# First tile of a gated minLSTM kernel: another order of loads, splits, turns and first half products

## The chip, the cores and the metric

The kernel runs on one core of one Trainium2 chip. The metric is the device time of one execution in microseconds (us); lower is better. Runs are given as their median.

## The reference, cut to what matters

`x` is 8192 tokens of 512 features, all float32. The tokens are normalised (`xn`), and four products of `xn` with 512x256 weights give the gates z and the candidates h~, fast and slow. A scan along the tokens and a second gate follow; beside them runs a small feed-forward network:

```python
xn = layernorm(x)
z  = sigmoid(concat(xn @ W_zf, xn @ W_zs) + b_z)
ht = concat(xn @ W_hf, xn @ W_hs) + b_h
h[t] = (1 - z[t]) * h[t-1] + z[t] * ht[t]
out = x + sigmoid(h @ W_g + b_g) * h + relu(xn @ Ws1)**2 @ Ws2
```

A routed part is added only where its probability is truncated to something other than zero; the kernel proves by a bound that it is not needed, and the branch is not taken.

## The kernel before, in words

The work goes in 16 tiles of 512 tokens. Features lie on the partitions, in four chunks (c = 0 to 3) of 128. Every float32 operand is split into a high part (rounded, by ScalarE) and a low part (the rest, by VectorE), and each product is the sum of three matmuls per chunk of the contraction (`three`, L772 to L779): 12 matmuls for a product of 512 contraction features. A weight is therefore usable only after `split_hi` on ScalarE (L361) and `split_lo` on VectorE (L520), in that order.

A tile has 18 products, numbered by unit: u = 2c is z of chunk c, u = 2c + 1 is h of chunk c (so z0 is unit 0, h0 unit 1, z1 unit 2, h1 unit 3, z2 unit 4), then two of the feed-forward network, then gate and output products. Units go to six PSUM banks in turn. TensorE announces each finished unit in `products_done`.

VectorE does for each chunk of a tile: `zh` = (product + bias) * z (L575), then the scan (L588). In chunk 0 the four statistics of the next tile (`ln_stats`, L459) stand between zh and the scan, and mean/variance (L469, L471) behind the scan. In the first tile the low parts of the weights of the next chunk stand at the head of each chunk: at c = 0 those of z1 and h1, at c = 1 those of z2 and h2, and so on. All this is an order written out by hand, and each engine works in its order.

The first tile comes in by a path of its own. x arrives as four blocks of 128 tokens (`x_tok[:, s, :]`). For each block s VectorE takes the statistics (`x0_stats`, L498 to L502), GpSimd the power for the standard deviation (L336), VectorE normalises (`x0_apply`, L506), TensorE turns the block by four transposes into bank pj[s + 1] (L896), ScalarE copies the bank to `xT_hi` (`x0T_hi_part`, L370), and VectorE writes `xT_lo` (`x0T_lo_part`, L514). Between the turns TensorE runs fillers (`keep_busy`, transposes of the identity into a bank that nobody reads, L785). After block 3's `xT_lo` VectorE turns the biases (L717), GpSimd spreads them (L341) and makes `neg_bz` (L344), which ScalarE needs for its first sigmoid pair (L395, L396).

The loads go out on two queues, SP's and ScalarE's: blocks 0 and 1 of x on SP, 2 and 3 on ScalarE, then z's and h's weights, half of each on either queue, 128 KB a load. ScalarE's split of a weight of z or h waits for all eight loads of its kind. SP then waits until all four blocks are normalised (`xn_ready`, L272) and issues tile 1's x, w1, W_g, w2 and more. TensorE's first product is z0 on the first 256 tokens, then h0 on them, then both on the other 256 (L810 to L820).

Of the kernel before, what the change touches and what calls it, by code (L numbers as in the profile page):

```python
# [12 lines left out]
P = 128  # L13
TOK = 512
SB = TOK // P
# [3 lines left out]
def minlstm_gated_moe_kernel(  # L19
# [26 lines left out]
    K = D // P  # L46
# [19 lines left out]
    with ctx:  # L66
# [104 lines left out]
        def pj_bank(u):  # L171
            return pj[u % NPJ]
# [32 lines left out]
        def columns(w, k, m):  # L205

            return w[:, k, m * P:(m + 1) * P]
# [32 lines left out]
        @block.sync  # L240
        def _(sp):
            def load_quad(t):
                for q in range(NQ):
                    sp.dma_start(x_q[q * Q:(q + 1) * Q, :, :], x_quad[q, :, bass.ts(t, G), :]).then_inc(xq_loaded, 16)

            def move_xn(t):

                sp.wait_ge(xn_ready, SB * t + SB)
                sp.wait_ge(xT_ready, K * t)
                xn_by_group = xn_q[:, :, :].rearrange("p (s i) j -> p s i j", i=NQ)  # L250
                for q in range(NQ):
                    for i in range(NQ):
                        sp.dma_start(xn_by_group[q * Q:(q + 1) * Q, :, i, :],
                                     x_tok[i * Q:(i + 1) * Q, :, q * P:(q + 1) * P]).then_inc(xn_moved, 16)

            def load_tok(t):
                sp.wait_ge(xn_moved, 16 * NQ * NQ * (t - 1))
                sp.dma_start(x_tok[:, :, :], x_v[:, bass.ts(t, SB), :]).then_inc(x_loaded, 16)

            def store(t):  # L260
                sp.wait_ge(y_ready, K * t + K)
                for q in range(NQ):
                    sp.dma_start(out_quad[q, :, bass.ts(t, G), :],
                                 y[q * Q:(q + 1) * Q, :, :]).then_inc(y_stored, 16)

            for s in range(2):
                sp.dma_start(x_tok[:, s, :], x_v[:, s, :]).then_inc(x0_loaded[s], 16)
            load_rows(sp, wz_in[:, :, 0:DF], w_zf, w_loaded["z"], (0, 1))
            load_rows(sp, wz_in[:, :, DF:D], w_zs, w_loaded["z"], (0, 1))
            load_rows(sp, wh_in[:, :, 0:DF], w_hf, w_loaded["h"], (0, 1))  # L270
            load_rows(sp, wh_in[:, :, DF:D], w_hs, w_loaded["h"], (0, 1))
            sp.wait_ge(xn_ready, SB)  # L272
            sp.dma_start(x_tok[:, :, :], x_v[:, SB:2 * SB, :]).then_inc(x_loaded, 16)
            load_rows(sp, w1_in, w_s1, w_loaded["w1"])
            load_rows(sp, wg_in, w_g, w_loaded["g"])
            sp.dma_start(w2_in, w_s2.rearrange("(k p) f -> p k f", p=P)).then_inc(w_loaded["w2"], 16)
            sp.dma_start(wr_in[:, :, :], w_r.rearrange("(k p) e -> p k e", p=P)).then_inc(w_loaded["r"], 16)
            load_quad(0)
            move_xn(1)
            load_tok(2)  # L280
            with sp.Fori(1, NT - 2) as t:
                store(t - 1)
                load_quad(t)
                move_xn(t + 1)
                load_tok(t + 2)
            store(NT - 3)
            load_quad(NT - 2)
            move_xn(NT - 1)
            store(NT - 2)
            load_quad(NT - 1)  # L290
            for half in range(2):
                sp.wait_ge(y_ready, K * (NT - 1) + K + half)
                g = half_groups(half)
                for q in range(2):
                    sp.dma_start(out_quad[q, :, (NT - 1) * G:NT * G, :][:, g, :],
                                 y[q * Q:(q + 1) * Q, g, :]).then_inc(y_stored, 16)
            sp.wait_ge(flag_ready, 1)
            routed = sp.value_load(flag[0:1, 0:1])
            sp.wait_ge(y_stored, 16 * NQ * (NT + 1))
            with sp.If(routed > 0):  # L300
                with sp.Fori(0, NT) as t:
                    sp.wait_ge(y_stored, t * 16 + 16 * NQ * (NT + 1))
                    sp.dma_start(x_tok[:, :, :], x_v[:, bass.ts(t, SB), :]).then_inc(fb_loaded, 16)
                    sp.dma_start(fb_y, out_v[:, bass.ts(t, SB), :]).then_inc(fb_loaded, 16)
                    with sp.Fori(0, NE) as e:
                        sp.wait_ge(fb_y_done, (t * NE + e) * SB + 1)
                        sp.dma_start(fb_w1, w_e1[bass.ds(e, 1), :, :].rearrange("a (k p) f -> p (a k) f", p=P)).then_inc(fb_w_loaded, 16)
                        sp.dma_start(fb_w2, w_e2[bass.ds(e, 1), :, :].rearrange("a (k p) f -> p (a k) f", p=P)).then_inc(fb_w_loaded, 16)
                    sp.wait_ge(fb_y_added, (t + 1) * (NE * SB) + 1)
                    sp.dma_start(out_v[:, bass.ts(t, SB), :], fb_y).then_inc(y_stored, 16)  # L310
                sp.wait_ge(y_stored, 16 * NQ * (NT + 1) + 16 * NT)
# [36 lines left out]

        @block.scalar
        def _(act):  # L350
            for s in range(2, SB):
                act.dma_start(x_tok[:, s, :], x_v[:, s, :]).then_inc(x0_loaded[s], 16)
            load_rows(act, wz_in[:, :, 0:DF], w_zf, w_loaded["z"], (2, 3))
            load_rows(act, wz_in[:, :, DF:D], w_zs, w_loaded["z"], (2, 3))
            load_rows(act, wh_in[:, :, 0:DF], w_hf, w_loaded["h"], (2, 3))
            load_rows(act, wh_in[:, :, DF:D], w_hs, w_loaded["h"], (2, 3))
            act.preload_act_table(ACT.Sigmoid)
            def split_hi(n, m, loads=NQ):
                full, hi, _ = W_IN[n]
# [15 lines left out]
                act.activation(hidT_hi[:, f, :], hid[:, f, :], ACT.Copy).then_inc(hid_hi_ready, 1)  # L375

            x0T_hi_part(0)
            x0T_hi_part(1)
            split_hi("z", 0, loads=2 * NQ)
            x0T_hi_part(2)  # L380
            split_hi("h", 0, loads=2 * NQ)
            x0T_hi_part(3)
            split_hi("z", 1, loads=2 * NQ)
            split_hi("h", 1, loads=2 * NQ)

            def one_tile(t, parity, last=False):
# [66 lines left out]
        def _(dve):  # L453
# [40 lines left out]
                                  ALU.subtract).then_inc(xT_lo_ready, 1)  # L494

            def x0_stats(s):
                dve.wait_ge(x0_loaded[s], 16)
                dve.bn_stats(stats[:, s, :], x_tok[:, s, :]).then_inc(stats_ready, 1)  # L498
                dve.wait_ge(stats_ready, s + 1)
                dve.bn_aggr(mean_rstd[:, s, :], stats[:, s, :]).then_inc(mean_var_ready, 1)  # L500
                dve.wait_ge(mean_var_ready, s + 1)
                dve.tensor_scalar(var_eps[:, s:s + 1], mean_rstd[:, s, 1:2], EPS, None, ALU.add).then_inc(var_eps_ready, 1)  # L502
# [58 lines left out]
            def one_tile(t, parity, last=False):  # L561


                first = isinstance(t, int) and t == 0
                for c in range(K):
                    if first and c < 3:
                        split_lo("z", c + 1)
                        split_lo("h", c + 1)
                    if first and c == 3:
                        split_lo_w1(0)  # L570
# [134 lines left out]
            x0_stats(2)  # L705
            x0_apply(1)
            x0T_lo_part(0)
            x0_stats(3)
            x0_apply(2)
            x0T_lo_part(1)  # L710
            x0_apply(3)
            split_lo("z", 0)
            x0T_lo_part(2)
            split_lo("h", 0)
            x0T_lo_part(3)
            dve.wait_ge(bias_loaded, 16 * 5)
# [54 lines left out]
        def _(pe):  # L771
# [15 lines left out]
            def one_tile(t, parity, last=False):  # L787
# [3 lines left out]
                for c in range(K):  # L791
                    for kind, (n, whi, wlo) in enumerate((("z", wz_hi, wz_lo), ("h", wh_hi, wh_lo))):
                        u = 2 * c + kind
                        if first and c == 0:
                            continue
                        if u in (0, 2, 4, 5):
                            reached(pe, sum_ready, K * t - {0: 3, 2: 2, 4: 1, 5: 0}[u])
# [6 lines left out]
                        if first:  # L804
# [2 lines left out]
                              [(columns(whi, k, c), columns(wlo, k, c), xT_hi[:, k, :], xT_lo[:, k, :]) for k in range(K)],  # L807
                              (lambda k: pe.wait_ge(xT_lo_ready, K * t + k + 1)) if u == 0 else None,
                              ).then_inc(products_done, 1)
                    if first and c == 0:  # L810
                        for half in range(2):
                            tok = slice(half * (TOK // 2), (half + 1) * (TOK // 2))
                            pe.wait_ge(xT_lo_ready, 2 * half + 2)
                            for u, n, whi, wlo in ((0, "z", wz_hi, wz_lo), (1, "h", wh_hi, wh_lo)):
                                pe.wait_ge(w_ready[n], 1)
                                mm = three(pj_bank(u)[:, tok],
                                           [(columns(whi, k, 0), columns(wlo, k, 0), xT_hi[:, k, tok], xT_lo[:, k, tok])
                                            for k in range(K)])
                                if half:
                                    mm.then_inc(products_done, 1)  # L820

                for f in range(KF):
                    if f == 0:
# [65 lines left out]
                out_product(3)  # L889

            pe.wait_ge(ident_ready, 1)
            keep_busy(24)
            for s, filler in enumerate((8, 14, 6, 4)):
                pe.wait_ge(xn_ready, s + 1)
                for k in range(K):
                    mm = pe.transpose(pj[s + 1][:, k * P:(k + 1) * P], xn_0[:, s, k * P:(k + 1) * P], ident[:, :])  # L896
                mm.then_inc(xT_ready, 1)
                keep_busy(filler)
            tiles(pe, one_tile)
            pe.wait_ge(flag_ready, 1)  # L900
            routed = pe.value_load(flag[0:1, 0:1])
# [63 lines left out]
```

## Time and profile before

| | |
|---|---|
| median of 3 runs | 720.27 us (720.01 to 720.71) |
| the profiled execution's own time | 720.12 us |
| its span, first to last instruction | 718.3 us |
| TensorE busy (PE) | 707.8 us, 99% of the span |
| VectorE busy (DVE) | 530.4 us, 74% |
| ScalarE busy (ACT) | 241.2 us, 34% |
| GpSimd busy (POOL) | 24.2 us, 3% |

How to read it: PE is TensorE's matmuls, PEld its weight loads, SP the engine that issues most DMAs; a line like L520 is the line of the kernel, and a helper's line stands for all who call it. Matmuls overlap, so the start of one to the start of the next is its cost. "idle before <-X" names the instruction or DMA that ended the engine's wait. Times in a timeline are us from the start of the span.

### The profile page before, as it was taken

To read this page: it belongs to the slowest core of one execution; us is meant where nothing else is said; L and a number is where in the kernel's file an instruction comes from. 1 tells how busy PE (TensorE), PEld (TensorE's weight loads), DVE (VectorE), ACT (ScalarE), POOL (GpSimd) and SP (SyncE) were. 2 spreads that over 40 slices of the span, in tenths; PEclk is the share of its full clock that TensorE was granted. 3 is DMA by queue.
4 is the path that set the end of the run, shared out by engine and by line. 5 is a ranking of instruction groups with operands and counts; after the bars stand their busy time and mean duration, and the time that the engine had idled before them with its cause. 6 is when DMAs were issued, how large, how long until landed. Compare 5 with 4: busy or idle time off the path is not lost.

```text
span 718.3 us, 9919 instructions
## 1 busy us (share of the span) xinstructions
PE 707.8 (99%) x3182; PEld 587.4 (82%) x3182; DVE 530.4 (74%) x893; ACT 241.2 (34%) x404; POOL 24.2 (3%) x38
## 2 busy tenths in 40 slices
PE   8999999999999999999999999999999999999995
PEld 8788888888888888888888888888888888888875
DVE  5898677776768768677786777767687686777665
ACT  3542323423233342333333233232333324233321
POOL 4000000000000000000000000000000000000000
PEclk9999999999999999999999999999999999999998
DMA  8925415253251633416254162542526344160502
GB/s 259 183 88 113 112 34 137 75 121 113 54 121 58 135 99 88 107 41 149 82 117 117 28 139 66 124 110 62 113 58 139 95 96 114 33 146 19 118 1 60
DMA packets 115136, 70.49 MB, mean 98 GB/s; under 512 B 7345, under 2 KB 106161, under 8 KB 115121
## 3 DMA queue, kind: packets, MB, share of 16 engines
q1 hardware_dynamic: 112432, 68.20, 39.4%
q10 hardware_dynamic: 2528, 2.10, 0.9%
q8 instruction: 8, 0.13, 0.1%
q14 instruction: 8, 0.06, 0.0%
q0 software_dynamic: 160, 0.01, 0.0%
HBM read 37.77 MB, written 16.78 MB: 76 GB/s over the span
## 4 chain that ended last, share of the span: by engine, by line
PE 95%; DVE 1%; ACT 0%; issue 0%; DVEq 0%
PE pj L779 95%; DVE stats L459 0%; DVE h L588 0%; DVE yT L656 0%; DVE y L659 0%; DVE y L627 0%; DVE gate L621 0%; DVE gate L615 0%; DVE gate L654 0%; ACT gate L429 0%; DVE y L647 0%; DVE y L633 0%; DVE yT L645 0%; DVE wz_lo L520 0%; DVE mean_rstd L469 0%
## 5 line engine op out<-in xcount | busy, mean ns | idle before, releaser
L575 DVE SCALAR_TENSOR_TENSOR zh<-pj,bias,z 128x512 f32<-128x512 f32 x64 | 48.1, 751 | 104.5 <-PE pj L779 95.2
L395 ACT ACTIVATE z<-pj,bias 128x512 f32<-128x512 f32 x64 | 44.0, 688 | 236.0 <-PE pj L779 236.0
L779 PE MATMUL pj<-xT_hi,wz_hi 128*128 128x512 f32 (+1 forms) x260 | 100.6, 387 | 0.3 <-DVE wz_lo L520 0.3
L779 PE MATMUL pj<-xT_hi,wz_lo 128*128 128x512 f32 (+1 forms) x260 | 100.3, 386 | 0.0
L779 PE MATMUL pj<-xT_hi,wh_hi 128*128 128x512 f32 (+1 forms) x260 | 100.3, 386 | 0.0
L779 PE MATMUL pj<-xT_lo,wz_hi 128*128 128x512 f32 (+1 forms) x260 | 100.3, 386 | 0.0
L779 PE MATMUL pj<-xT_hi,wh_lo 128*128 128x512 f32 (+1 forms) x260 | 100.3, 386 | 0.0
L779 PE MATMUL pj<-xT_lo,wh_hi 128*128 128x512 f32 (+1 forms) x260 | 100.3, 386 | 0.0
L779 PE MATMUL pj<-h_hi,wg_hi 128*128 128x512 f32 (+1 forms) x256 | 99.3, 388 | 0.0
L779 PE MATMUL pj<-h_lo,wg_hi 128*128 128x512 f32 (+1 forms) x256 | 99.2, 387 | 0.0
L779 PE MATMUL pj<-h_hi,wg_lo 128*128 128x512 f32 (+1 forms) x256 | 99.2, 387 | 0.0
L429 ACT ACTIVATE gate<-pj,bias 128x512 f32<-128x512 f32 x63 | 43.4, 688 | 126.7 <-PE pj L779 126.7
L588 DVE TENSOR_TENSOR_SCAN h<-a,h,zh 128x512 f32<-128x512 f32 x60 | 76.8, 1281 | 0.5
L615 DVE TENSOR_TENSOR gate<-gate,h 128x512 f32<-128x512 f32 x63 | 42.9, 681 | 34.6 <-ACT gate L429 34.6
L779 PEld LDWEIGHTS pj<-xT_hi,wz_hi 128*128 128x128 f32 x260 | 48.8, 188 | 10.7 <-DVE wz_lo L520 0.8
L779 PEld LDWEIGHTS pj<-xT_hi,wh_hi 128*128 128x128 f32 x260 | 48.9, 188 | 9.9
L779 PEld LDWEIGHTS pj<-xT_lo,wz_hi 128*128 128x128 f32 x260 | 48.8, 188 | 9.8
L779 PEld LDWEIGHTS pj<-xT_lo,wh_hi 128*128 128x128 f32 x260 | 48.8, 188 | 9.8
L779 PEld LDWEIGHTS pj<-xT_hi,wz_lo 128*128 128x128 f32 x260 | 48.9, 188 | 9.8
L779 PEld LDWEIGHTS pj<-xT_hi,wh_lo 128*128 128x128 f32 x260 | 48.8, 188 | 9.8
L779 PEld LDWEIGHTS pj<-h_hi,wg_lo 128*128 128x128 f32 x256 | 48.1, 188 | 9.9
L779 PEld LDWEIGHTS pj<-h_lo,wg_hi 128*128 128x128 f32 x256 | 48.1, 188 | 9.8
(94 smaller groups left out, 1119.7 us busy)
## 6 DMA issues: line engine op xcount, KB each, us to landing
x_q<-in_L_attn_x_dram SPq DMA_DIRECT2D x64, 256.0 KB, 5.2
x_tok<-in_L_attn_x_dram SPq DMA_DIRECT2D x15, 1024.0 KB, 5.3
xn_q<-x_tok SPq DMA_DIRECT2D x240, 64.0 KB, 2.1
out_dram<-y SPq DMA_DIRECT2D x60, 256.0 KB, 4.2
gate<-in_L_attn_W_g_dram SPq DMA_DIRECT2D x4, 256.0 KB, 8.3
x_tok<-in_L_attn_x_dram SPq DMA_DIRECT2D x2, 256.0 KB, 4.0
x_tok<-in_L_attn_x_dram ACTq DMA_DIRECT2D x2, 256.0 KB, 4.4
hid<-in_L_ffn_Ws_dram SPq DMA_DIRECT2D x4, 128.0 KB, 5.9
```

The source lines that it names most:

```text
L395: act.activation(z[:, c % 2, :], u[:, :], ACT.Sigmoid, bias=bias[:, c:c + 1]).then_inc(z_a_ready, 1)
L429: act.activation(gate[:, m, :], pj_bank((GATE_LAST if last else GATE)[m])[:, :], ACT.Sigmoid, bias=bias[:, 2 * K + m:2 * K + m + 1]).then_ ...
L575: dve.scalar_tensor_tensor(zh[:, c % 2, :], pj_bank(Z_H + 2 * c + 1)[:, :], bias[:, K + c:K + c + 1], z[:, c % 2, :], ALU.add, ALU.mult).t ...
L588: dve.tensor_tensor_scan(h[:, c, :], a[:, c % 2, :], zh[:, c % 2, :], 0.0 if first else h[:, c, TOK - 1:TOK], ALU.mult, ALU.add).then_inc( ...
L615: dve.tensor_tensor(gate[:, m, :], gate[:, m, :], h[:, m, :], ALU.mult).then_inc(gated_ready, 1)
L779: mm = pe.matmul(dst, st, mv, start=(i == 0 and j == 0), stop=end)
```

## The change

x's blocks 0 to 2 are loaded in halves of 64 partitions, one half on SP's queue and one on ScalarE's; z's weights come next, still half on either queue; then block 3, whole, and all of h's weights on SP's queue. ScalarE and VectorE split z0 and z1 before h0, between the blocks. TensorE works z0, z1 and h0 on the first 256 tokens between the turns of blocks 2 and 3, with fewer fillers, and the other 256 tokens of the three afterwards; z1 is no longer worked as one product of 512 tokens.

```diff
-            for s in range(2):
-                sp.dma_start(x_tok[:, s, :], x_v[:, s, :]).then_inc(x0_loaded[s], 16)
+            for s in range(SB - 1):
+                sp.dma_start(x_tok[0:P // 2, s, :], x_v[0:P // 2, s, :]).then_inc(x0_loaded[s], 16)
             load_rows(sp, wz_in[:, :, 0:DF], w_zf, w_loaded["z"], (0, 1))
             load_rows(sp, wz_in[:, :, DF:D], w_zs, w_loaded["z"], (0, 1))
-            load_rows(sp, wh_in[:, :, 0:DF], w_hf, w_loaded["h"], (0, 1))
-            load_rows(sp, wh_in[:, :, DF:D], w_hs, w_loaded["h"], (0, 1))
+            sp.dma_start(x_tok[:, SB - 1, :], x_v[:, SB - 1, :]).then_inc(x0_loaded[SB - 1], 16)
+            load_rows(sp, wh_in[:, :, 0:DF], w_hf, w_loaded["h"])
+            load_rows(sp, wh_in[:, :, DF:D], w_hs, w_loaded["h"])
...
-            for s in range(2, SB):
-                act.dma_start(x_tok[:, s, :], x_v[:, s, :]).then_inc(x0_loaded[s], 16)
+            for s in range(SB - 1):
+                act.dma_start(x_tok[P // 2:P, s, :], x_v[P // 2:P, s, :]).then_inc(x0_loaded[s], 16)
...
-            load_rows(act, wh_in[:, :, 0:DF], w_hf, w_loaded["h"], (2, 3))
-            load_rows(act, wh_in[:, :, DF:D], w_hs, w_loaded["h"], (2, 3))
...
             x0T_hi_part(0)
+            split_hi("z", 0, loads=2 * NQ)
             x0T_hi_part(1)
-            split_hi("z", 0, loads=2 * NQ)
+            split_hi("z", 1, loads=2 * NQ)
             x0T_hi_part(2)
             split_hi("h", 0, loads=2 * NQ)
             x0T_hi_part(3)
-            split_hi("z", 1, loads=2 * NQ)
             split_hi("h", 1, loads=2 * NQ)
...
-                dve.wait_ge(x0_loaded[s], 16)
+                dve.wait_ge(x0_loaded[s], 16 if s == SB - 1 else 32)
...
+                    if first and 0 < c < 3:
+                        split_lo("z", c + 1)
                     if first and c < 3:
-                        split_lo("z", c + 1)
                         split_lo("h", c + 1)
...
             x0T_lo_part(0)
+            split_lo("z", 0)
+            x0T_lo_part(1)
+            x0_apply(2)
+            split_lo("z", 1)
             x0_stats(3)
-            x0_apply(2)
-            x0T_lo_part(1)
+            x0T_lo_part(2)
             x0_apply(3)
-            split_lo("z", 0)
-            x0T_lo_part(2)
             split_lo("h", 0)
             x0T_lo_part(3)
...
-                        if first and c == 0:
+                        if first and u < 3:
                             continue
...
-                    if first and c == 0:
-                        for half in range(2):
-                            tok = slice(half * (TOK // 2), (half + 1) * (TOK // 2))
-                            pe.wait_ge(xT_lo_ready, 2 * half + 2)
-                            for u, n, whi, wlo in ((0, "z", wz_hi, wz_lo), (1, "h", wh_hi, wh_lo)):
-                                pe.wait_ge(w_ready[n], 1)
...
-            keep_busy(24)
-            for s, filler in enumerate((8, 14, 6, 4)):
+            def turn_x0(s):
                 pe.wait_ge(xn_ready, s + 1)
                 for k in range(K):
                     mm = pe.transpose(pj[s + 1][:, k * P:(k + 1) * P], xn_0[:, s, k * P:(k + 1) * P], ident[:, :])
                 mm.then_inc(xT_ready, 1)
-                keep_busy(filler)
+
+            def first_half(u, half):
+                c, tok = u // 2, half_tokens(half)
+                n, whi, wlo = (("z", wz_hi, wz_lo), ("h", wh_hi, wh_lo))[u % 2]
+                pe.wait_ge(w_ready[n], c + 1)
+                return three(pj_bank(u)[:, tok],
+                             [(columns(whi, k, c), columns(wlo, k, c), xT_hi[:, k, tok], xT_lo[:, k, tok])
+                              for k in range(K)])
+
+            keep_busy(20)
+            turn_x0(0)
+            keep_busy(6)
+            turn_x0(1)
+            keep_busy(12)
+            pe.wait_ge(xT_lo_ready, 2)
+            first_half(0, 0)
+            turn_x0(2)
+            first_half(2, 0)
+            turn_x0(3)
+            first_half(1, 0)
+            pe.wait_ge(xT_lo_ready, 4)
+            for u in range(3):
+                first_half(u, 1).then_inc(products_done, 1)
```

## Rows read from the trace of the kernel before

**Rows 1.** Waits of TensorE's products: us in total, times, longest.

```profile
PE pj L779 <- DVE wz_lo L520: 0.3, 1, 0.3
```

**Rows 2.** The chain that ended last, in order of time: start, us, what.

```profile
20.04 1.78 DVE stats L459 x3
...
24.36 669.50 PE pj L779 x2952
```

**Rows 3.** Timeline of VectorE from 18 us: start, us, engine, line, operation.

```profile
18.69 0.75 DVE L575 SCALAR_TENSOR_TENSOR zh<-pj,bias,z 128x512 f32<-128x512 f32 x1 [2.77 <-PE pj L779]
...
23.62 0.68 DVE L520 TENSOR_TENSOR wz_lo<-wz_in,wz_hi 128x512 fp32r<-128x512 f32 x1
```

**Rows 4.** Timeline of TensorE's weight loads: z0's first and second half begin.

```profile
12.53 0.19 PEld L779 LDWEIGHTS pj<-xT_hi,wz_hi 128*128 128x128 f32 x1
...
15.41 0.19 PEld L779 LDWEIGHTS pj<-xT_hi,wz_hi 128*128 128x128 f32 x1
```

**Rows 5.** Loads of z's weights, by tile: the last issues, and landing.

```profile
L203 ACTq DMA_DIRECT2D wz_in<-in_L_attn_W_zs_dram x2: 454/503/552, 2.6 to 3.2; - x2
...
DMA to landing us min/median/max: 5.0/5.9/6.2
```

**Rows 6.** Stretches: us, busy of five engines, PEclk, DMA share, GB/s.

```profile
8.00:9.00 1.00, 1.00 (x10) 0.83 (x9) 1.00 (x3) 0.38 (x1) 0.79 (x1) 1.00 1.14 347
...
14.00:15.00 1.00, 1.00 (x10) 1.00 (x10) 1.00 (x4) 0.73 (x2) 0.26 (x1) 1.00 1.02 389
```

**Rows 7.** Timeline of VectorE, 4 to 15 us.

```profile
4.46 0.70 DVE L498 BATCH_NORM_STATS2 stats<-x_tok 128x6 f32<-128x512 f32 x1 [4.46 <-DMA x_tok<-in_L_attn_x_dram]
...
9.02 0.68 DVE L498 BATCH_NORM_STATS2 stats<-x_tok 128x6 f32<-128x512 f32 x1
...
10.03 0.54 DVE L506 TENSOR_SCALAR xn_q<-x_tok,mean_rstd 128x512 f32<-128x512 f32 x1
10.48 0.69 DVE L514 TENSOR_TENSOR xT_lo<-pj,xT_hi 128x512 fp32r<-128x512 f32 x1
11.08 0.54 DVE L506 TENSOR_SCALAR xn_q<-x_tok,mean_rstd 128x512 f32<-128x512 f32 x1
...
13.24 0.69 DVE L520 TENSOR_TENSOR wh_lo<-y,wh_hi 128x512 fp32r<-128x512 f32 x1 [0.42 <-ACT wh_hi L361]
13.85 0.68 DVE L514 TENSOR_TENSOR xT_lo<-pj,xT_hi 128x512 fp32r<-128x512 f32 x1
14.45 0.22 DVE L717 STREAM_TRANSPOSE bias_cols<-bias_rows 32x64 f32<-32x64 f32 x1
```

**Rows 8.** Timeline of all engines: block 2's turn, ScalarE's copy, split, sigmoid.

```profile
10.62 0.42 PEld L896 LDWEIGHTS pj<-ident,xn_q 128*128 128x128 f32 x4
...
11.31 0.60 ACT L370 ACTIVATE xT_hi<-pj 128x512 fp32r<-128x512 f32 x1 [0.96 <-PE pj L896]
...
12.58 0.63 ACT L361 ACTIVATE wh_hi<-y 128x512 fp32r<-128x512 f32 x1 [0.67 <-DMA y<-in_L_attn_W_hs_dram]
...
17.16 0.69 ACT L395 ACTIVATE z<-pj,bias 128x512 f32<-128x512 f32 x1 [2.43 <-PE pj L779]
```

**Rows 9.** Timeline of GpSimd: block 3's power, and `neg_bz`.

```profile
10.19 0.78 POOL L336 TENSOR_TENSOR mean_rstd<-var_eps,minus_half 128x1 f32<-128x1 f32 x1 [1.28 <-DVE var_eps L502]
...
16.80 0.24 POOL L344 TENSOR_SCALAR neg_bz<-bias 128x4 f32<-128x4 f32 x1
```

**Rows 10.** Timeline of TensorE: fillers, and the first turn.

```profile
1.53 4.17 PE L785 MATMUL tp<-ident 128*128 128x128 f32 x24 [1.53 <-POOL ident L319]
7.09 0.66 PE L896 MATMUL pj<-ident,xn_q 128*128 128x128 f32 x4 [1.40 <-DVE xn_q L506]
...
9.04 1.69 PE L785 MATMUL tp<-ident 128*128 128x128 f32 x14
```

**Rows 11.** Timeline of SP's queue: the load of tile 1's x.

```profile
11.65 0.40 SPq L273 DMA_DIRECT2D x_tok<-in_L_attn_x_dram  x1
```

**Rows 12.** DMA issues from 0 to 40 us: count, KB, us to landing.

```profile
x_tok<-in_L_attn_x_dram SPq DMA_DIRECT2D x1, 1024.0 KB, 5.5
```

More of the change, by code:

```diff
@@ L809, in one_tile @@
                               ).then_inc(products_done, 1)
-                    if first and c == 0:
-                        for half in range(2):
-                            tok = slice(half * (TOK // 2), (half + 1) * (TOK // 2))
-                            pe.wait_ge(xT_lo_ready, 2 * half + 2)
-                            for u, n, whi, wlo in ((0, "z", wz_hi, wz_lo), (1, "h", wh_hi, wh_lo)):
-                                pe.wait_ge(w_ready[n], 1)
[L816 to L820, printed above, removed]
                 for f in range(KF):
```

## The prediction

> **What bounds the kernel now.** I read the waits of TensorE first, then the chain that ended last, then the timeline of the first 25 us, engine by engine. The span is 718.3 us; the profiled execution took 720.12 us (1.8 us lie around the span) and the median of the runs is 720.27, so both differ by 0.15 and every shift below is added to the median. TensorE waits for another engine's data only three times: for the identity, for the first normalised tokens, and once, for 0.3 us, for `wz_lo` [rows 1]. The chain runs through VectorE's statistics of tile 1 at 20.04 us and from 24.36 us on is one piece of 669.5 us of TensorE [rows 2]. So of the first tile only the moment counts at which the product z2 (unit 4) starts, 24.36 us. **What sets that moment is VectorE, not TensorE.** It starts the first zh at 18.69, then works through four statistics, the scan and the mean/variance, and only then splits z2 at 23.62 [rows 3]; the product z2 follows 0.74 us after that start. From zh(0) to z2 on TensorE it is 5.67 us, none of it touched by the change. zh(0) itself needs product h0 complete (unit 1): the second token halves of z0 and h0 begin at 15.41 [rows 4], and zh(0) begins 3.28 us later. So the question is one: **when does zh(0) start in the new order?**
>
> **The parts of the change.**
>
> *x in halves, z next.* The last z load was issued at 3.2 and took at most 6.2 us, so it landed at 9.4 [rows 5]. x of block 3 (0.26 MB) is no longer ahead of it; at 347 GB/s [rows 6] that is 0.75 us: z lands at 8.65, an estimate. The first block's x landed at about 4.46, when VectorE began [rows 7]; without block 2's 0.26 MB beside it, at 389 GB/s [rows 6], it may come 0.67 us sooner. Bounds for that are 0 and 0.67; it does not matter, since the next step waits for z either way.
>
> *z0's split moves ahead of block 1's.* ScalarE now splits z0 before it copies block 1, and VectorE splits z0 before `x0T_lo(1)`. Before, this block's `xT_lo` started at 10.48 [rows 7] and waited for no weights. Now: ScalarE's z0 at 8.65; VectorE's z0 0.66 later (as 12.58 to 13.24 for h0 [rows 7, 8]) at 9.31; `xT_lo(1)` one VectorE step later, 0.61 (13.24 to 13.85 [rows 7]), at 9.92. ScalarE's copy of block 1 follows z0 and is no later than that.
>
> *Half products between the turns.* TensorE starts a product 0.74 us after the start of the VectorE operation it waits for (above), so z0's first half starts at 10.66. One half is 1.44 us: z0's and h0's first halves filled 12.53 to 15.41 [rows 4]. Turn 2 now stands behind it: 12.10. From there it is a relay, with the steps of before: turn to ScalarE's copy 0.69 (10.62 to 11.31 [rows 8]), 12.79; copy to `xT_lo(2)` 0.66, 13.45; VectorE's next, `x0_apply(3)`, 0.61 later, 14.06; apply to turn 3 0.59 (10.03 to 10.62 [rows 7, 8]), 14.65; its copy 0.69, 15.34; `xT_lo(3)` 0.66, **16.00, where it was 13.85 before** [rows 7]. TensorE idles between z1's first half, which ends near 14.0, and turn 3: the halves fill the gaps but hold up the turn.
>
> Off this relay: block 3's statistics start at 11.59 (`x0_apply(2)` at 10.53, z1's split 0.45 later by 10.03 to 10.48, then 0.61); GpSimd's power starts 1.17 us after the statistics (9.02 to 10.19) and takes 0.78 [rows 7, 9], done at 13.54, before 14.06. h0's split on VectorE starts at 14.51, so h0's first half runs from 15.25 to 16.69 and ends just as block 3 is ready.
>
> *Second halves.* `xT_lo(3)` at 16.00 lets them start at 16.74, and zh(0), with 3.28, at 20.02. There is a second way to the same point: the bias transpose now follows `xT_lo(3)` by 0.60 as before (13.85 to 14.45), and from its start to the end of `neg_bz` is 2.59 us (14.45 to 17.04) [rows 7, 9], so 19.19; the first sigmoid waits for that, takes 0.69 [rows 8] and ends at 19.9. A tie, both 1.3 later than before. z2 starts at 20.02 + 5.67 = 25.69 against 24.36: **+1.33 us**. TensorE would be there long before: 16.74 plus three halves and the full h1 of two halves, 7.20, is 23.94. It saves work ahead and then waits 1.75 us instead of 0.3.
>
> *Edits costed at nothing.* z1 in halves instead of whole streams the same columns. Eighteen fillers fewer lie in idle time. ScalarE issues seven loads instead of ten, before anything waits for it; SP issues sixteen instead of ten. h on SP alone: with only SP's queue at work 389 GB/s moved, against 347 with both [rows 6], so 1.31 MB of x3 and h after z need some 3.8 us more, to 12.4; h0's split is at 13.3 on ScalarE (behind the copy of 12.79), cover 0.9 us. If h were later than that it would hold up the copy of block 3 behind it. SP's load of tile 1's x follows the fourth normalised block: 11.65 before [rows 11], 0.57 behind `x0_apply(3)` at 11.08 [rows 7], now 14.6; it takes 5.5 us [rows 12], so 20.1, and VectorE wants it after zh(0) at 20.7: cover 0.6, the thinnest, and if it is gone, every further tenth is paid. w1 stands behind it (0.5 MB more at 389 GB/s, near 21.5) and its products come after the four that follow z2's start at 25.7, 2.88 us each. h1's split on VectorE ends well before 21.
>
> *The clock.* The first 24 fillers took 4.17 us, 0.174 each; 14 later ones 1.69, 0.12 each [rows 10]. After the first fillers TensorE stood idle for 1.40 us and the granted clock stayed at its upper level, 2.4 GHz (1.00 in the stretch from 8 to 9 us [rows 6]). The new order has idle stretches of 1.4 to 1.75 us, so I take no change of level. The Trainium skill (TensorE: Matmul & The Clock Gate, Part 1: The HAM clock gate) holds that the low clock is the default and that activity alone releases it. By it, idle time put into this stretch can cost a second start at 1.2 GHz, and the sum would be that of the rival "clock" below, 722.9 instead of 721.6; the idle 1.40 us of this trace speaks against it.
>
> **Bounds of the sum.** The soft term is z's landing. If it came so early that it no longer binds, `xT_lo(1)` would follow x: `xT_lo(0)`, one step of 0.61 before the statistics at 9.02 [rows 7], comes 0.67 sooner, at 7.74, and two steps later, at 8.96, `xT_lo(1)`, so the shift is +0.4. If z landed as before, 9.4, the shift is +2.1.
>
> **The rivals.** A change of over 0.2%, 1.44 us, is about what a measurement of this kernel tells from no change.
> - *TensorE sets the pace, as its early halves suggest* (not slower). If the wait at z2 did not follow zh(0), TensorE would reach z2 at 23.94 and gain 0.42: 719.85. For it: products start 1.9 us earlier. Against: the chain of waits already runs through VectorE there [rows 1 to 3]. It decides from zh(0) at 18.3 or before, `xT_lo(3)` at 14.3 or before; two turns behind two hand-offs make that unlikely. 0.12, with the case that nothing moves.
> - *z is no sooner* (slower by over 0.2%): the halves and the order change nothing in the total, and two queues interleave. Landing at 9.4 gives +2.1, 722.35; it decides from 8.75 on. 0.16.
> - *The clock falls* in the wait of 1.75 us before z2 or in the gaps of the prologue: the first fillers show the loss, 4.17 less 24 at 0.12, 1.3 us, on top of 1.33: 722.9. 0.05.
> - *The forecast*, a later zh(0) and a longer wait at z2, +0.4 to +2.1: 0.67.
>
> **How the numbers follow.** The likeliest is 720.27 + 1.33 = 721.6. Of the forecast's 0.67 some 0.40 lie below 1.44 and 0.27 above; with the rivals that makes same 0.40 + 0.11 = 0.51, slower 0.27 + 0.16 + 0.05 = 0.48 and faster 0.01. I move 0.03 to faster from slower for a chain that I read wrongly: 0.04, 0.51, 0.45. The forecast's own range is 720.7 to 722.35; with the rivals' near ends, 720.3 to 722.8.
>
> **What would show it.** Right: TensorE's wait for `wz_lo` before z2 grows from 0.3 to some 1.7 us; z0's first half starts near 10.7; `x0_apply(3)` near 14.1 and the last `xT_lo` of the tile near 16.0; zh(0) near 20; the piece of TensorE at the end of the chain still lasts 669 us. Wrong: z2 starting before 24.4; zh(0) before 18.7; block 3 normalised before 12; a new wait for h weights on ScalarE ahead of block 3's copy; VectorE waiting for tile 1's x; a granted clock under 1.00 before 30 us.

## The result, and the profile after

| | before | after |
|---|---|---|
| median of 6 runs each | 720.13 us (719.96 to 720.71) | 723.17 us (722.84 to 723.72) |
| the profiled execution's own time | 720.12 us | 722.97 us |
| its span | 718.3 us | 721.2 us |
| z2 (unit 4) starts on TensorE | 24.36 us | 27.21 us |

The changed kernel is slower by 3.04 us: ratio 1.0042, 95% interval 1.0029 to 1.0055. I had forecast 721.6 and a range that ended at 722.8. In the two profiled executions z2 starts 2.85 us later and the kernel takes 2.85 us longer, so the whole loss is made before z2.

The chain that ended last, of the changed kernel (start, us, what), answers to [rows 2]:

```profile
22.89 1.78 DVE stats L458 x3
...
26.47 0.69 DVE wz_lo L519
27.16 0.04 issue
27.21 669.50 PE pj L780 x2952
```

From z2 on it is the same 669.50 us as before. The waits of TensorE in the changed kernel (us, times, longest) answer to [rows 1]:

```profile
PE pj L780 <- DVE xT_lo L513: 2.1, 1, 2.1
PE pj L780 <- DVE wz_lo L519: 1.6, 1, 1.6
```

TensorE's wait at z2 grew from 0.3 to 1.6 us, as forecast, and a wait of 2.1 us before the very first product is new. The timeline of ScalarE in the changed kernel shows what that one goes back to:

```profile
7.56 0.60 ACT L369 ACTIVATE xT_hi<-pj 128x512 fp32r<-128x512 f32 x1 [1.56 <-PE pj L885]
10.20 0.63 ACT L360 ACTIVATE wz_hi<-wz_in 128x512 fp32r<-128x512 f32 x1 [2.03 <-DMA wz_in<-in_L_attn_W_zs_dram]
...
15.15 0.63 ACT L360 ACTIVATE wh_hi<-y 128x512 fp32r<-128x512 f32 x1 [0.17 <-DMA y<-in_L_attn_W_hs_dram]
```

ScalarE stands 2.03 us before z0's split, until z's last load lands at 10.2. My sum had 8.65. h's last load lands at 15.1, where I had 12.4. VectorE's timeline of the changed kernel answers to [rows 7] and [rows 3]:

```profile
3.76 0.69 DVE L497 BATCH_NORM_STATS2 stats<-x_tok 128x6 f32<-128x512 f32 x1 [3.76 <-DMA x_tok<-in_L_attn_x_dram]
...
10.86 0.69 DVE L519 TENSOR_TENSOR wz_lo<-wz_in,wz_hi 128x512 fp32r<-128x512 f32 x1 [1.97 <-ACT wz_hi L360]
11.47 0.68 DVE L513 TENSOR_TENSOR xT_lo<-pj,xT_hi 128x512 fp32r<-128x512 f32 x1
...
15.62 0.54 DVE L505 TENSOR_SCALAR xn_q<-x_tok,mean_rstd 128x512 f32<-128x512 f32 x1
...
17.53 0.69 DVE L513 TENSOR_TENSOR xT_lo<-pj,xT_hi 128x512 fp32r<-128x512 f32 x1 [0.78 <-ACT xT_hi L369]
...
21.54 0.75 DVE L575 SCALAR_TENSOR_TENSOR zh<-pj,bias,z 128x512 f32<-128x512 f32 x1 [2.53 <-ACT a L395]
```

Against the sum, step by step: z's landing is late by 1.55 (10.20 for 8.65), `xT_lo(1)` by 1.55 (11.47 for 9.92), block 3's normalisation by 1.56 (15.62 for 14.06), its `xT_lo` by 1.53 (17.53 for 16.00), zh(0) by 1.52 (21.54 for 20.02), z2 by 1.52 (27.21 for 25.69). The relay itself was right to 0.05 us a step. One term on this path was wrong, and it stood at the head.

### The profile page after: what moved, and what is told of

Its sections match the earlier page's. It is cut to its first block, busy times and chain, and to the rows that moved or that the text cites. A ratio compares the mean times of both kernels' runs of the same rounds, so it can differ in the third digit from the quotient of the medians.

```text
span 721.2 us, 9910 instructions
## 1 busy us (share of the span) xinstructions
PE 707.6 (98%) x3176; PEld 587.0 (81%) x3176; DVE 530.7 (74%) x893; ACT 241.3 (33%) x404; POOL 23.3 (3%) x38
## 4 chain that ended last, share of the span: by engine, by line
PE 94%; DVE 1%; ACT 0%; issue 0%; DVEq 0%
PE pj L780 94%; DVE stats L458 0%; DVE h L588 0%; DVE yT L656 0%; DVE y L659 0%; DVE y L627 0%; DVE gate L615 0%; DVE gate L621 0%; ACT gate L428 0%; DVE wz_lo L519 0%; DVE gate L654 0%; DVE y L633 0%; DVE y L647 0%; DVE yT L645 0%; DVE mean_rstd L468 0%
## 5 line engine op out<-in xcount | busy, mean ns | idle before, releaser
L780 PEld LDWEIGHTS pj<-h_hi,wg_hi 128*128 128x128 f32 x256 | 48.0, 188 | 9.9
```

The costliest lines, as they stand in the source:

```text
L780: mm = pe.matmul(dst, st, mv, start=(i == 0 and j == 0), stop=end)
```

## The experiments

Each was run beside the kernel before on the same chip; the kernel before had medians of 720.18 to 720.29 there. Times are medians. What comes from a profile comes from one execution, whose own time is named where it is far from the median: with the loads of before the executions of a kernel lie within 0.3 to 0.9 us of each other, with other loads most lie within 0.6 to 2.7.

**1. Which of the loads makes z late?** First h's weights go back to both queues:

```diff
-            load_rows(sp, wh_in[:, :, 0:DF], w_hf, w_loaded["h"])
-            load_rows(sp, wh_in[:, :, DF:D], w_hs, w_loaded["h"])
+            load_rows(sp, wh_in[:, :, 0:DF], w_hf, w_loaded["h"], (0, 1))
+            load_rows(sp, wh_in[:, :, DF:D], w_hs, w_loaded["h"], (0, 1))
...
+            load_rows(act, wh_in[:, :, 0:DF], w_hf, w_loaded["h"], (2, 3))
+            load_rows(act, wh_in[:, :, DF:D], w_hs, w_loaded["h"], (2, 3))
```

> The changed kernel with h's weights again half on SP's queue and half on ScalarE's. Theory (h alone on SP's queue moves slowly and crowds the last of z's loads): h lands near 12.5 instead of 15.1, z's last load near 9.2 instead of 10.2, everything behind it follows one for one, z2 starts near 26.2 instead of 27.2, time near 722.2. Rival (x's halves delay z): z stays at 10.2, z2 at 27.2, time 723.2; only h comes sooner, and nothing waits for it.

723.01 us (1.0039, 1.0025 to 1.0053). z came no sooner: ScalarE's split starts at 10.59 and z2 at 27.58. The theory fell, its rival stands. Then x's blocks whole:

```diff
-            for s in range(SB - 1):
-                sp.dma_start(x_tok[0:P // 2, s, :], x_v[0:P // 2, s, :]).then_inc(x0_loaded[s], 16)
+            for s in (0, 2):
+                sp.dma_start(x_tok[:, s, :], x_v[:, s, :]).then_inc(x0_loaded[s], 16)
...
-            for s in range(SB - 1):
-                act.dma_start(x_tok[P // 2:P, s, :], x_v[P // 2:P, s, :]).then_inc(x0_loaded[s], 16)
+            act.dma_start(x_tok[:, 1, :], x_v[:, 1, :]).then_inc(x0_loaded[1], 16)
...
```

> The changed kernel with blocks 0 and 2 of x whole on SP's queue and block 1 whole on ScalarE's, everything else left. Rival of the first run (x's halves delay z): z's last load lands near 9.2, z2 starts near 26.2, time 722.2. Theory (h on one queue is to blame): z moves by 0.3 us at most, time 722.9 to 723.4.

722.62 us (1.0033, 1.0018 to 1.0047). ScalarE's timeline with whole blocks:

```profile
9.06 0.63 ACT L359 ACTIVATE wz_hi<-wz_in 128x512 fp32r<-128x512 f32 x1 [0.52 <-DMA wz_in<-in_L_attn_W_zs_dram]
...
14.94 0.63 ACT L359 ACTIVATE wh_hi<-y 128x512 fp32r<-128x512 f32 x1 [0.72 <-DMA y<-in_L_attn_W_hs_dram]
```

z lands 1.14 us sooner. Only 0.49 of it reached z2 (26.72): h, at 14.9, was now waited for (0.72 us on ScalarE, 0.23 on TensorE before h0's first half), and two turns were slow, of which below. The landing differs from one execution to the next, so one pair of profiles does not give the size: in this order z landed at 10.10 to 10.59 in five profiled executions with halved x, and at 8.84, 9.06 and 9.59 in three with whole blocks (experiments 1, 2 and 4). The two groups stay apart, by some 1.2 us in the mean. So x's halves delay z. The other side of it is the kernel before with nothing but x's blocks halved:

```diff
-            for s in range(2):
-                sp.dma_start(x_tok[:, s, :], x_v[:, s, :]).then_inc(x0_loaded[s], 16)
+            for s in range(SB):
+                sp.dma_start(x_tok[0:P // 2, s, :], x_v[0:P // 2, s, :]).then_inc(x0_loaded[s], 16)
...
-            for s in range(2, SB):
-                act.dma_start(x_tok[:, s, :], x_v[:, s, :]).then_inc(x0_loaded[s], 16)
+            for s in range(SB):
+                act.dma_start(x_tok[P // 2:P, s, :], x_v[P // 2:P, s, :]).then_inc(x0_loaded[s], 16)
...
```

> The kernel before with one edit: each of x's four blocks in two partition halves, one on either queue; all else as before. Theory (halved blocks take longer to issue, 0.6 to 0.7 us instead of 0.43, and move more slowly): from 2 to 6 us near 265 GB/s instead of 312, z's last load near 10.5 instead of 9.5, h near 13.6 instead of 12.6; ScalarE's split of h0 stands ahead of its copy of block 3, so zh(0) and z2 come some 1.0 us later, time near 721.2. Rival (the halves are free, x3 and h behind z on one queue delay z): 312 GB/s, z at 9.5, time 720.2.

721.80 us over 10 runs (1.0020, 1.0011 to 1.0030): the halves alone cost the kernel before 1.5 us. Its profile is of the slowest of the ten (722.98), with z at 12.4. The stretches from 2 to 6 us (columns as in [rows 6]) of the kernel before, of the changed one, of whole blocks and of the halves alone, one fence each:

```profile
2.00:6.00 4.00, 3.69 (x24) 3.45 (x22) 1.47 (x4) 0.19 (x1) 2.97 (x6) 1.00 0.90 312
```
```profile
2.00:6.00 4.00, 4.00 (x20) 3.65 (x18) 1.93 (x6) 1.28 (x1) 3.27 (x6) 1.00 0.96 264
```
```profile
2.00:6.00 4.00, 4.00 (x20) 3.66 (x18) 1.72 (x5) 1.28 (x1) 3.27 (x6) 1.00 0.93 306
```
```profile
2.00:6.00 4.00, 4.00 (x22) 4.00 (x21) 1.89 (x5) 0.00 (x0) 3.29 (x6) 1.00 0.96 263
```

With whole blocks 306 and 312 GB/s moved in this stretch, with halves 264 and 263, and the DMA engines were no less busy (0.96 against 0.93 and 0.90). Over 4 us that is some 0.18 MB, 0.6 us. The halves also go out more slowly. SP's queue of the changed kernel, then of whole blocks:

```profile
0.73 2.15 SPq L267 DMA_DIRECT2D x_tok<-in_L_attn_x_dram  x3
2.92 1.07 SPq L203 DMA_DIRECT2D wz_in<-in_L_attn_W_zf_dram  x2
```
```profile
0.73 0.89 SPq L267 DMA_DIRECT2D x_tok<-in_L_attn_x_dram  x2
1.66 0.91 SPq L203 DMA_DIRECT2D wz_in<-in_L_attn_W_zf_dram  x2
```

0.72 us for a half, 0.45 for a whole block: the first load of z goes out at 2.92; three loads at 0.45 us would have let it out at about 2.1.

Is it the partitions? The halves were cut by features instead, 128 partitions each:

```diff
-                sp.dma_start(x_tok[0:P // 2, s, :], x_v[0:P // 2, s, :]).then_inc(x0_loaded[s], 16)
+                sp.dma_start(x_tok[:, s, 0:D // 2], x_v[:, s, 0:D // 2]).then_inc(x0_loaded[s], 16)
...
-                act.dma_start(x_tok[P // 2:P, s, :], x_v[P // 2:P, s, :]).then_inc(x0_loaded[s], 16)
+                act.dma_start(x_tok[:, s, D // 2:D], x_v[:, s, D // 2:D]).then_inc(x0_loaded[s], 16)
```

> The changed kernel with x's blocks 0 to 2 halved by features instead of partitions: each half goes to all 128 partitions. If it is the partition halves that cost, block 2 lands sooner than 5.8 (near 5.3) and z by as much (9.7), time 722.7. If pieces of 1 KB cost as much as halves do, nothing changes: 723.2.

722.94 us (1.0041, 1.0027 to 1.0055). These go out at 0.45 us each, and yet 271 GB/s moved from 2 to 6 us and z landed at 10.55 (in an execution of 724.31; the five lie between 722.32 and 724.99, so the time does not tell 722.7 from 723.2). z came no sooner: issue time is not the whole cause, and neither is the cut across partitions. z2 started 17.90 us behind z there, 0.9 more than in the other runs with halves (experiment 3), because TensorE's clock fell from 13.7 us on (last section). Halving costs, either way; why the DMA engines move halves more slowly stays open.

**2. h on one queue.** The order of its quarters was changed, so that neighbours write to different halves of the partitions:

```diff
-            load_rows(sp, wh_in[:, :, 0:DF], w_hf, w_loaded["h"])
-            load_rows(sp, wh_in[:, :, DF:D], w_hs, w_loaded["h"])
+            load_rows(sp, wh_in[:, :, 0:DF], w_hf, w_loaded["h"], (0, 2, 1, 3))
+            load_rows(sp, wh_in[:, :, DF:D], w_hs, w_loaded["h"], (0, 2, 1, 3))
```

> The changed kernel with h's loads still all on SP's queue, but their quarters in the order 0, 2, 1, 3, so that neighbours in the queue write to different halves of the 128 partitions. Theory (loads in flight that all write to one half of the partitions move slowly): the rate from 10 to 13 us rises from about 228 GB/s to some 300, and h lands near 13.5 instead of 15.1. Rival (one queue alone carries less, wherever it writes): 228 GB/s and 15.1 as before. For z both leave room: 9.5 to 10.2, time 722.5 to 723.2.

723.26 us (1.0054, 1.0034 to 1.0074, with one of six executions at 727.56; the medians stand at 1.0043). The stretch from 11 to 13 us of the changed kernel, of the alternating quarters and of both queues (experiment 1):

```profile
11.00:13.00 2.00, 0.80 (x6) 0.80 (x7) 2.00 (x4) 0.83 (x2) 0.00 (x0) 1.00 1.13 227
```
```profile
11.00:13.00 2.00, 0.89 (x7) 0.89 (x8) 2.00 (x4) 0.73 (x2) 0.00 (x0) 1.00 1.12 263
```
```profile
11.00:13.00 2.00, 1.36 (x12) 1.12 (x11) 1.75 (x4) 1.22 (x3) 0.00 (x0) 1.00 1.07 296
```

Alternating gave back 36 GB/s, about half of what both queues give back: neither theory alone. h's last load, issued at 8.8 and at most 5.9 us on its way, landed by 14.7, not at 13.5. The Trainium skill (SBUF — State Buffer, Door 1: The DMA port swizzle) says that a transfer to partitions 0 to 31, or 0 to 63, reaches half of the 16 DMA ports and about 218 GB/s at most. The 227 GB/s here, 4% above that figure, agree in the main, and so does that they rise when neighbours lie on different sides; that alternating gives back only part is not in that rule.

**3. The order alone, the loads alone.** The changed order with the loads of the kernel before:

```diff
-            for s in range(SB - 1):
-                sp.dma_start(x_tok[0:P // 2, s, :], x_v[0:P // 2, s, :]).then_inc(x0_loaded[s], 16)
+            for s in range(2):
+                sp.dma_start(x_tok[:, s, :], x_v[:, s, :]).then_inc(x0_loaded[s], 16)
...
```

> The loads of the kernel before (x in whole blocks 0, 1 on SP and 2, 3 on ScalarE, then z, then h on both queues) under the changed order of splits, turns and halves. Theory (in the new order everything follows z's landing one for one, z2 starts 17.0 us after it): z at 9.5, z2 near 26.5, time near 722.3, little scatter. Rival (the loads alone made the kernel slower, the new order is free): 720.2.

722.40 us, 722.03 to 722.59 in 7 runs (1.0030, 1.0019 to 1.0041). z's split on ScalarE starts at 9.24, z2 at 26.25, 17.01 us later; in the changed kernel it is 27.21 less 10.20, 17.01 as well, with h on both queues 27.58 less 10.59, 16.99, with alternating quarters 27.12 less 10.10, 17.02. Shown: in the new order z2 follows z one for one while z is the last to be waited for and the clock holds, and **the order alone costs 2.2 us**, with z no later than the kernel before could have had it (9.4). The prediction's own steps give 26.28 for z at 9.24; 26.25 was measured. The changed loads under the old order:

```diff
...
+            sp.dma_start(x_tok[:, SB - 1, :], x_v[:, SB - 1, :]).then_inc(x0_loaded[SB - 1], 16)
+            load_rows(sp, wh_in[:, :, 0:DF], w_hf, w_loaded["h"])
+            load_rows(sp, wh_in[:, :, DF:D], w_hs, w_loaded["h"])
...
-                dve.wait_ge(x0_loaded[s], 16)
+                dve.wait_ge(x0_loaded[s], 16 if s == SB - 1 else 32)
```

> The changed loads under the order of the kernel before. Theory: block 3 of x lands near 11.1 and holds up its statistics, which stood at 9.02, and h near 15.1 holds up ScalarE's copy of block 3 behind h0's split; zh(0) near 21.2, z2 near 26.9, time near 722.7. Rival (the loads are harmless, the order of the work alone is slower): 720.2.

723.90 us (1.0047, 1.0032 to 1.0063, four executions): worse than expected. Block 3's statistics stood waiting 3.05 us, until 12.04, TensorE stood idle for 3.02 us and its clock fell (last section), and z2 started at 28.77 (execution of 724.55). Which order fits the new loads better is not shown, since the interval overlaps that of the change (1.0029 to 1.0055); the old pair beats both.

**4. The chain through VectorE.** In the changed kernel the splits of z2 and h2 moved ahead of tile 1's statistics, those of z3 and h3 ahead of its normalisation:

```diff
-                    if first and 0 < c < 3:
-                        split_lo("z", c + 1)
-                    if first and c < 3:
-                        split_lo("h", c + 1)
+                    if first and c == 0:
+                        split_lo("h", 1)
...
+                    if first and c < 2:
+                        split_lo("z", c + 2)
+                        split_lo("h", c + 2)
                     if c:
                         lo_part(t, c - 1)
```

> The changed kernel with VectorE's splits of z2, h2 ahead of tile 1's statistics and of z3, h3 ahead of tile 1's normalisation. Theory (VectorE's chain from zh(0) to z2's split passes the delay on): TensorE's wait of 2.0 us before z2 goes, z2 starts near 25.5, time near 721.4. Rival (the wait comes back at h2, z3 or w1, because VectorE has the same work): 722.5 to 723.2, with the wait to be seen further on.

722.54 us (1.0037, 1.0025 to 1.0049), 0.63 less than the change, where I had 1.8; the interval overlaps the change's. The wait at z2 is gone; the longest waits of products in its profile are short:

```profile
PE pj L781 <- DVE xT_lo L513: 0.5, 1, 0.5
```

That execution took 721.84, 1.13 less than the change's, with z 0.3 later (10.49), and no wait of a product comes back behind z2. So the mechanism is shown; what it is worth in the median is not told apart from nothing. With whole blocks and h on both queues, the edits of experiment 1 together:

```diff
+            for s in (0, 2):
+                sp.dma_start(x_tok[:, s, :], x_v[:, s, :]).then_inc(x0_loaded[s], 16)
...
+            load_rows(sp, wh_in[:, :, 0:DF], w_hf, w_loaded["h"], (0, 1))
...
+            act.dma_start(x_tok[:, 1, :], x_v[:, 1, :]).then_inc(x0_loaded[1], 16)
...
+            load_rows(act, wh_in[:, :, 0:DF], w_hf, w_loaded["h"], (2, 3))
...
```

> The changed kernel with whole x blocks (0, 2 on SP's queue, 1 on ScalarE's) and h's weights half on either queue; z still before block 3 and h. Theory (halved x costs z over 1 us; with whole blocks z lands near 9.0, and h on one queue was the next bound, near 14.9): z near 9.0, h near 13, z2 17.0 us behind z at 26.1, time near 722.0. Rival (h is no bound): z2 stays at 26.7 as with whole blocks alone, 722.6.

722.05 us (1.0027, 1.0017 to 1.0037), z2 at 26.56, 17.7 behind z (8.84), since z was no longer the last: block 1's copy was. And with the splits moved too:

> The same with VectorE's splits of z2, h2, z3 and h3 moved forward. Theory (with the best loads and without VectorE's chain TensorE sets the pace): second halves from about 17.1, z2 near 24.3, time near 720.1, no better than the kernel before and some 0.3 behind it with the same splits (719.8). Rival (the earlier halves are a gain once the waits are out of the way): 719.3 or less.

720.92 us (1.0011, 1.0001 to 1.0021): 0.8 over the theory, and no gain over the kernel before. In its profile (720.95) the waits behind zh(0) are gone, but one of 1.4 us before the first product is left:

```profile
PE pj L782 <- DVE xT_lo L514: 1.4, 1, 1.4
```

Its chain runs back to z, which landed at 9.59 there where the theory had 9.0, and z2 starts at 24.83 instead of 24.3. So early halves gave nothing with the waits behind zh(0) out of the way; what they would give if z came sooner was not tested.

**5. A version slightly ahead of both.** The kernel before with the splits moved:

```diff
-                    if first and c < 3:
-                        split_lo("z", c + 1)
-                        split_lo("h", c + 1)
+                    if first and c == 0:
+                        split_lo("z", 1)
+                        split_lo("h", 1)
...
+                    if first and c < 2:
+                        split_lo("z", c + 2)
+                        split_lo("h", c + 2)
                     if c:
                         lo_part(t, c - 1)
```

> The kernel before with the same move of the splits. Theory: its wait of 0.48 us before z2 goes, z2 starts near 23.9, time 719.7. Rival (the wait comes back further on): 720.2.

719.79 us (0.9993, 0.9984 to 1.0002): not told apart from the kernel before. The waits of TensorE (execution of 720.32, the slowest of eleven) show the old one gone and a new one, at w2's split:

```profile
PE pj L782 <- DVE w_lo L520: 0.4, 1, 0.4
```

So w2's splits went ahead of the first turn of tile 1's x:

```diff
-                next_x((0,), ())
+                if not first:
+                    next_x((0,), ())
                 for f in range(KF):
                     hid_lo_part(t, f)
                 if first:
                     for m in range(K):
                         split_lo("w2", m)
+                    next_x((0,), ())
                 next_x((1,), ())
```

> The kernel before with VectorE's splits of z2, h2, z3, h3 moved forward and, in the first tile, w2's splits ahead of the first turn of tile 1's x. Theory (moving the splits let TensorE run on to w2, where it then waited 0.6 us for the split): that wait goes too, time 719.3. Rival (it comes back once more): 719.8.

719.64 us, 719.46 to 719.81 in 11 runs (0.9990, 0.9981 to 0.9999). Its chain has one piece of TensorE from the first product's stretch on:

```profile
13.05 680.34 PE pj L784 x3024
```

No wait is left for it; the gain is 0.6 us where I expected 1.0, and the interval just excludes no change.

## Why the prediction was wrong

- **Right: what bounds.** z2's start sets the end, and VectorE's chain from zh(0) sets z2's. 5.67 us lay between them before and after (27.21 less 21.54).
- **Right: the direction and the relay.** Turn 2 behind z0's half, block 3 behind turn 2: each step within 0.05 us of the working.
- **Wrong, and without effect: the tie at its end.** By the code zh(0) waits for the first sigmoid of the pair, z (L572), and for product h0 (L573). In the changed kernel z had ended at 20.92; h0's last matmul ended at 21.42:

```profile
20.23 0.69 ACT L394 ACTIVATE z<-pj,bias 128x512 f32<-128x512 f32 x1 [2.21 <-POOL neg_bz L345]
```
```profile
21.14 0.28 PE L780 MATMUL pj<-xT_lo,wh_hi 128*128 128x256 f32 x1
```

  So TensorE set zh(0) (21.54), 3.26 us behind its second halves at 18.28, as worked out. The "<-ACT a" in VectorE's row above names the second sigmoid, which zh does not wait for. The way through `neg_bz` came out some 0.5 us earlier against the sum, because GpSimd's spreading took 1.36 us where the kernel before had 1.96; why is not shown.
- **Wrong: "z lands at 8.65, an estimate".** The step counted bytes only: 0.26 MB less ahead of z, at the rate of before. It landed at 10.2. In this pair of profiles whole blocks bring it to 9.06, so 1.14 of the 1.55 us are x's halves: 0.72 us to issue one where a whole block takes 0.45, a difference that the sum put at nothing, and 264 GB/s where 312 had moved. The rest, 0.4, is the byte step itself: z landed at 9.24 with the loads of before in the new order (experiment 3), and with block 3 behind it and whole blocks at 8.84, 9.06 and 9.59, at most 0.4 us sooner where I had 0.75. Why it is so little no run shows; h on one queue is not it (experiment 1).
- **Wrong: the bound of that term.** I took "z as before, 9.4" for the latest it could come. Nothing excluded that halved loads move more slowly than whole ones. The trace of before has no half load of x, so the term needed an end above 9.4; with one at 10.2 the range would have held the result. The same hole is in the rival *z is no sooner*, which had the right term and stopped short.
- **Wrong, and without effect in this kernel: "389 GB/s with only SP's queue at work".** That stretch [rows 6] carried tile 1's x, to all 128 partitions. h's loads go to 32 each. The trace of before showed such a stretch, when w1 and W_g, loads in quarters like h's, were in flight on SP's queue alone, later loads queued behind them:

```profile
18.00:20.00 2.00, 2.00 (x12) 1.72 (x11) 1.31 (x3) 1.47 (x3) 0.00 (x0) 1.00 1.06 214
```

  h came at 15.1 instead of 12.4, and my cover of 0.9 us was not there. (The working was at odds with itself too: 1.31 MB in 3.8 us is the rate of 347, not of 389.) With z so late ScalarE lost only 0.17 us by it; with whole blocks h was the next to be waited for.
- **Wrong, and hidden here: fillers costed at nothing.** In the changed kernel their cost lay behind z. Where z came sooner it showed (last section).
- **The rival that TensorE sets the pace** fell as argued. With the waits behind zh(0) taken away the early halves are no gain either: 720.92 against 719.79 for the same move of splits in the kernel before.

## What to carry to other kernels

Work pulled forward into gaps is worth only what the next serial chain lets through: find the instruction that releases the first unbroken stretch of the bounding engine, and follow what releases that, before counting filled gaps. When a step is made to wait for a load, put bounds on the landing from loads of the same shape (partitions, piece size, queue), on both sides, and not from total bytes; halving a load to spread it over two queues slowed everything queued behind it here. Scatter went with the loads here, not with the order: with the loads of before the new order spread over 0.56 us (seven executions), while the old order with halved x spread over 1.68 (ten).

## What the runs showed of the hardware that I had not expected

**The rise of TensorE's clock came at another time in each execution, 20 fillers did not always reach it, and in two executions it fell again.** In the three executions that follow the granted clock shows 1.00 in every stretch of the first 30 us, but the fillers' spacing tells the level of the start: 0.213 us apart at the lower one (1.2 GHz), 0.109 at the upper (2.4 GHz). TensorE's timelines of the kernel before, of the changed kernel and of whole x blocks; the third fence's turns ran at the lower level:

```profile
1.53 4.17 PE L785 MATMUL tp<-ident 128*128 128x128 f32 x24 [1.53 <-POOL ident L319]
7.09 0.66 PE L896 MATMUL pj<-ident,xn_q 128*128 128x128 f32 x4 [1.40 <-DVE xn_q L506]
```
```profile
1.53 4.53 PE L786 MATMUL tp<-ident 128*128 128x128 f32 x20 [1.53 <-POOL ident L320]
6.64 0.88 PE L885 MATMUL pj<-ident,xn_q 128*128 128x128 f32 x4 [0.58 <-DVE xn_q L505]
```
```profile
1.53 4.53 PE L785 MATMUL tp<-ident 128*128 128x128 f32 x20 [1.53 <-POOL ident L320]
6.79 1.12 PE L884 MATMUL pj<-ident,xn_q 128*128 128x128 f32 x4 [0.73 <-DVE xn_q L504]
...
8.98 1.06 PE L884 MATMUL pj<-ident,xn_q 128*128 128x128 f32 x4
```

In the kernel before the clock rose within the 24 fillers (24 in 4.17 us); in the changed one all 20 ran slowly (4.53 us), the engine went idle, and the clock rose during the first turn. With whole blocks both first turns, 1.12 and 1.06 us instead of 0.66, were still slow after an idle time of 0.73 us; so were they with h on both queues, with the early splits and with whole blocks and both queues, four of nine profiled executions with 20 fillers and none of five with 24 (one of the five had its first turn slow in part, 0.85 us).

The two falls are in the profiles of the new loads under the old order (experiment 3) and of the halves by features (experiment 1), and here the granted clock shows them:

```profile
13.65 1.12 PE L895 MATMUL pj<-ident,xn_q 128*128 128x128 f32 x4 [3.02 <-DVE xn_q L505]
14.00:15.00 1.00, 1.00 (x7) 1.00 (x6) 1.00 (x3) 0.20 (x1) 0.00 (x0) 0.50 0.23 65
```
```profile
12.56 0.39 PE L780 MATMUL pj<-xT_hi,wz_hi 128*128 128x256 f32 x1 [2.32 <-DVE xT_lo L513]
14.00:15.00 1.00, 1.00 (x7) 1.00 (x7) 0.50 (x3) 0.00 (x0) 0.35 (x1) 0.50 0.62 121
```

In the first the engine had stood idle for 3.02 us, and the turn after it took 1.12 us instead of 0.66. In the second it had stood idle for 2.32 us and then worked for 1.2 us before the clock fell; it was back at its upper level at about 17 us. In the changed kernel it stood idle for 2.1 us there, and the clock held. By the Trainium skill (TensorE: Matmul & The Clock Gate, Part 1: The HAM clock gate) the low clock is the default and activity releases it; these traces agree. My rival of the falling clock, at 0.05, did not come true in the profile of the changed kernel, but it was no remote one: two of the twelve variants met it. A start that the fillers do not reach was not in my sum at all. Where z landed early the slow turns cost: block 1's copy came at 10.08 with whole blocks, 1.0 us after z0's split had started, instead of 0.5.
